# Narrow heads' queries and keys split into bf16 pieces before they are laid out for 32-row heads, and a convolution kernel's products moved within the stage

## The edit

Queries and keys are projected once, unpadded, into one bank. ScalarE and VectorE split that into three bf16 pieces of 128 rows x 512 columns (queries and keys side by side). TensorE then copies the pieces to their places, 32 rows a head, with constant 0/1 matrices in bf16 (three products sum into each place), and VectorE takes the queries and ScalarE the keys out of the banks, two chunks at a time. The rows of maxima use bank 1 in place of bank 0, so the first pass waits for the maximum before it and no longer for the added rows. The ring of key places has four places in place of three. The doublings 0 and 1 of the powers run in the tiled stage, 2 and 3 in the differential stage (before: 0, 1, 2 in the differential stage and 3 in the narrow-head stage); the kernel's products and copies stand beside the second norm of the narrow-head stage, and its ordering transfers stand ahead of and among those of the keys. All beats of the stage are set anew (list left out, but for these: products begin at -2.43 in steps of 0.57, second norm -1.12, projection 9.05, copying products from 12.45, heads from 15.29).

```diff
-    piece = lambda order: np.tile(np.concatenate([np.repeat(order, DH3), np.zeros(32 - 6 * DH3, int)]), 4)
-    pq, pk = piece([1, 1, 2, 1, 2, 3]), piece([1, 2, 1, 3, 2, 1])
-    ones = np.tile((np.arange(32) >= 6 * DH3) & (np.arange(32) < 6 * DH3 + 3), 4)
-    c["later_pieces"] = np.stack([-1 * (pq >= 2), -1 * (pq == 3), ones - 1 * (pk >= 2), -1 * (pk == 3), 0 * ones, ones], 1).astype(np.float32)
+    copies = np.zeros((128, 2, H3 // 4, 3, 128), np.float32)
+    for x, order in enumerate(((1, 1, 2, 1, 2, 3), (1, 2, 1, 3, 2, 1))):
+        for h in range(H3):
+            for n, piece in enumerate(order):
+                for d in range(DH3):
+                    copies[DH3 * h + d, x, h // 4, piece - 1, 32 * (h % 4) + DH3 * n + d] = 1
+    c["copies16"] = (copies.view(np.uint32) >> 16).astype(np.uint16).reshape(128, -1).view(np.float32)
+    of_max = (np.arange(128) % 32 >= 6 * DH3) & (np.arange(128) % 32 < 6 * DH3 + 3)
+    c["key_ones"] = of_max.astype(np.float32)[:, None]
...
             g.load_next(e)
+            g.kernel.move_powers(e)
         @block.gpsimd
         def _(e):
@@ -1722,9 +1728,8 @@
             e.memset(mask16[:, 128:256], 0.0).then_inc(masked, 1)
             e.tensor_copy(mask16[:, 256:W], causal[:, :]).then_inc(masked, 1)
             e.wait_ge(masked, MASKED)
-            for k in (0, 1, 2):
-                for _ in g.kernel.double(e, k):
-                    pass
+            for _ in g.kernel.last_powers(e):
...
-        RING = 3
-        aff, w_q, w_k, w_v, later, w_o, w_1, w_2, cols = (w[n] for n in ("aff", "w_q", "w_k", "w_v", "later", "w_o", "w_1", "w_2", "cols"))
+        RING = 4
+        aff, w_qk, w_v, ones, w_o, w_1, w_2, cols = (w[n] for n in ("aff", "w_qk", "w_v", "ones", "w_o", "w_1", "w_2", "cols"))
+        copies16 = w["copies16"][:, :].bitcast(BF16).rearrange("p (x n i r) -> p x n i r", x=2, n=NC, i=3)
+        SPREAD_BANKS = (1, 2, 3, 0, 1, 2, 3, 1)
...
-                left = sb("left", [128, 2 * NC * T])
-                self.left = left[:, :].rearrange("p (f x n t) -> p f x n t", f=2, x=2, n=NC // 2)
+                mixed = sb("mixed", [128, 2 * 4 * CH * T])
+                self.pt = mixed[:, :].rearrange("p (n j c t) -> p n j c t", n=2, j=4, c=CH)
+                self.pieces = mixed[:, 0:3 * T].bitcast(BF16).rearrange("p (k t) -> p k t", k=3)
+                self.left = mixed[:, 3 * T:5 * T]
...
-                for hf in range(2):
-                    for x, w_x in enumerate((w_q, w_k)):
-                        yield self.half(hf, x, "project")
-                        if hf:
-                            e.wait_ge(*self.rest_done.of(0, x))
-                        else:
-                            e.wait_ge(*self.affine.of(0))
-                        for n in range(NC // 2):
-                            m = e.matmul(self.B[2 * x + n // 2][:, T * (n % 2):T * (n % 2) + T], w_x[:, NC // 2 * hf + n, :], self.xn[:, :], start=True, stop=True)
-                        m.then_inc(self.projected.sem, 1)
+                yield self.at("project")
+                e.wait_ge(*self.affine.of(0))
+                for x in range(2):
+                    m = e.matmul(self.B[0][:, T * x:T * x + T], w_qk[:, x, :], self.xn[:, :], start=True, stop=True)
+                m.then_inc(self.projected.sem, 1)
                 yield self.at("values")
-                e.wait_ge(*self.rest_done.of(0, 3))
+                e.wait_ge(*g.kernel.copied.of(0, 2 * self.z + 1))
                 for ch in range(CH):
                     m = e.matmul(self.B[3][:, D * ch:D * ch + D], self.xn[:, 128 * ch:128 * ch + 128], w_v[:, :], start=True, stop=True)
                 m.then_inc(self.values.sem, 1)
+            def taken(self, i):
+                return (self.q_taken, self.k_taken)[i % 2].of(0, i // 2)
+            def spread_pieces(self, e):
+                for i, bank in enumerate(SPREAD_BANKS):
+                    n, x = 2 * (i // 2), i % 2
+                    yield self.at("spread", b["spread_step"] * i)
+                    if i == 0:
+                        e.wait_ge(*self.left_done.of(0, 1))
+                    if i == 1:
+                        e.wait_ge(*g.kernel.copied.of(0, 2 * self.z))
+                    if i == 2:
+                        e.wait_ge(*self.v_done.of(0))
+                    before = [k for k in range(i) if SPREAD_BANKS[k] == bank]
+                    if before:
+                        e.wait_ge(*self.taken(before[-1]))
+                    for c_ in range(2):
+                        for k in range(3):
+                            m = e.matmul(self.B[bank][:, T * c_:T * c_ + T], copies16[:, x, n + c_, k, :], self.pieces[:, k, T * x:T * x + T], start=k == 0, stop=k == 2)
+                    m.then_inc(self.spread.sem, 1)
...
-                yield self.head(4 * (ck - 2)) if ck > 1 else self.at("heads", -8)
+                yield self.head(4 * (ck - 3)) if ck > 1 else self.at("heads", -12)
                 if ck == 1:
                     e.wait_ge(*self.zeroed.of(0))
-                e.wait_ge(*self.pieces[2 * ck // NC].of(0, 1))
+                e.wait_ge(*self.k_taken.of(0, ck // 2))
...
+                if h % 8 == 0:
+                    e.wait_ge(*self.q_taken.of(0, ck // 2))
                 if h == 0:
-                    e.wait_ge(*self.rest_done.of(0, 2))
-                    e.wait_ge(*self.pieces[0].of(0, 1))
-                elif h == H3 // 2:
-                    e.wait_ge(*self.added.of(0, ck - 1))
-                    e.wait_ge(*self.pieces[1].of(0, 1))
-                elif h % 4:
+                    e.wait_ge(*self.k_taken.of(0, 1))
+                else:
                     e.wait_ge(*self.max.of(0, h - 1))
-                else:
-                    e.wait_ge(*self.added.of(0, ck - 1))
                 if ck and h % 4 == 0:
                     e.wait_ge(*self.key_alone(ck))
                 q, k = self.operands(h)
@@ -1912,8 +1925,9 @@
                 yield self.head(4 * ck + 3) + b["rows"]
                 e.wait_ge(*self.split.of(0, 3 * ck + 2))
+                e.wait_ge(*(self.exp.of(0, 4 * ck - 2) if ck else self.k_taken.of(0, NC // 2 - 1)))
                 for t in range(CH):
-                    m = e.matmul(self.B[0][:, 128 * t:128 * t + 128], self.max_cols[:, ck % 2, t, :, :].rearrange("p a b -> p (a b)"), ident16[:, :], start=True, stop=True)
+                    m = e.matmul(self.B[1][:, 128 * t:128 * t + 128], self.max_cols[:, ck % 2, t, :, :].rearrange("p a b -> p (a b)"), ident16[:, :], start=True, stop=True)
                 m.then_inc(self.rows.sem, 1)
...
-                if h >= 2:
-                    e.wait_ge(*self.exp.of(0, h - 2))
+                e.wait_ge(*(self.exp.of(0, h - 2) if h >= 2 else self.k_taken.of(0, NC // 2 - 1)))
...
-            def pieces_on_scalar(self, e, hf, x):
-                part = self.part(hf, x)
-                yield self.half(hf, x, "first")
-                e.wait_ge(*self.projected.of(0, 2 * hf + x))
-                for n in range(2):
-                    a = e.activation(part[:, 2 * n:2 * n + 2, :], self.B[2 * x + n][:, :].rearrange("p (c t) -> p c t", c=2), ACT.Identity, bias=later[:, 4 + x:5 + x])
-                a.then_inc(self.first.sem, 1)
-                yield self.half(hf, x, "second")
-                e.wait_ge(*self.rest_done.of(0, 2 * hf + x))
-                e.activation(part, self.rest_of(hf, x), ACT.Copy).then_inc(self.second.sem, 1)
-                if hf:
-                    yield self.half(hf, x, "third")
-                    e.wait_ge(*self.second.of(0, 2 + x))
-                    e.activation(self.scaled[:, x, :, :], part, ACT.Copy, scale=later[:, 2 * x + 1:2 * x + 2]).then_inc(self.third.sem, 1)
+            def pieces_on_scalar(self, e):
+                yield self.at("piece0")
+                e.wait_ge(*self.projected.of(0))
+                e.activation(self.pieces[:, 0, :], self.B[0][:, :], ACT.Copy).then_inc(self.piece.sem, 1)
+                yield self.at("piece1")
+                e.wait_ge(*self.left_done.of(0, 0))
+                e.activation(self.pieces[:, 1, :], self.left[:, :], ACT.Copy).then_inc(self.piece.sem, 1)
+            def keys_on_scalar(self, e):
+                for m in range(NC // 2):
+                    yield self.at("keys", 2 * b["spread_step"] * m)
+                    e.wait_ge(*self.spread.of(0, 2 * m + 1))
+                    e.activation(self.k16[:, 2 * m:2 * m + 2, :], self.B[SPREAD_BANKS[2 * m + 1]][:, :].rearrange("p (c t) -> p c t", c=2), ACT.Identity,
+                                 bias=ones[:, :]).then_inc(self.k_taken.sem, 1)
...
-            def rest(self, e, hf, x):
-                yield self.half(hf, x, "rest")
-                e.wait_ge(*self.first.of(0, 2 * hf + x))
-                for n in range(2):
-                    m = e.scalar_tensor_tensor(self.rest_of(hf, x)[:, 2 * n:2 * n + 2, :], self.part(hf, x)[:, 2 * n:2 * n + 2, :], later[:, 2 * x:2 * x + 1],
```

(129 more changed lines are left out.)

## The program it belongs to

```python
# L2_ffn: 32 heads of 4 features
xn = (x - mu) / jnp.sqrt(var + 1e-05) * ln_g + ln_b
q = (xn @ wq).reshape(B, S, H, hd)
k = (xn @ wk).reshape(B, S, H, hd)
v = (xn @ wv).reshape(B, S, H, hd)
att = jnp.einsum('bqhd,bkhd->bhqk', q, k) / np.float32(np.sqrt(hd))
p = jax.nn.softmax(att, axis=-1)
o = jnp.einsum('bhqk,bkhd->bqhd', p, v).reshape(B, S, D) @ wo + x
...
# L3_attn: the kernel of the convolution, found from its parameters alone
l = jnp.arange(length, dtype=jnp.float32)
V = jnp.exp(dtA[:, :, None] * l[None, None, :])
K = 2.0 * jnp.real(jnp.einsum('hn,hnl->hl', Ct, V))
```

## Where the time went without the edit

| | |
|---|---|
| time before, median of 3 runs | 786.52 us (780.87 to 797.23) |
| the profiled execution | 780.9 us |
| span of its slowest core (core 7) | 779.1 us |
| spans of the 8 cores | 774.0 to 779.1 us |
| mean granted TensorE clock, core 7 | 0.944 |
| busy share: TensorE, VectorE, ScalarE, GpSimd | 88%, 74%, 66%, 51% |

### Its profile

How to read it: one execution, slowest core, us unless ns; L and a number is a source line. 1 busy time by engine, 2 the same in 40 slices (tenths; PEclk the granted TensorE clock), 3 DMA queues, 4 the chain that set the end, 5 groups by cost and what they waited for, 6 DMA issues and landing times. The chain is left out here.

```text
span 779.1 us, 19730 instructions; the slowest of 8 cores (774.0 to 779.1 us)
## 1 busy us (share of the span) xinstructions
PE 686.3 (88%) x7753; PEld 482.3 (62%) x7753; DVE 577.2 (74%) x1199; ACT 516.0 (66%) x1156; POOL 401.0 (51%) x524
## 2 busy tenths in 40 slices
PE   6778999999999999999999999766999776999981
PEld 4653677567666765776577568644767554455671
DVE  3657996998799789969995998243669829688267
ACT  3325877787778877777877887555369649477631
POOL 2606874685567557737873685058380076621010
PEclk9998999999999999999999999877899888599995
DMA  8402010114013210601060101030020010500000
GB/s 229 155 15 70 2 50 2 49 40 155 1 49 92 104 46 4 190 5 49 2 192 3 48 27 27 1 109 1 1 89 2 1 71 11 120 17 13 4 6 13
DMA packets 19405, 40.17 MB, mean 52 GB/s; under 512 B 6760, under 2 KB 12904, under 8 KB 17136
## 3 DMA queue, kind: packets, MB, share of 16 engines
q1 hardware_dynamic: 19312, 38.90, 17.2%
HBM read 24.47 MB, written 0.26 MB: 32 GB/s over the span
## 5 line engine op out<-in xcount | busy, mean ns | idle before, releaser
L1032 POOL TENSOR_TENSOR wb_work<-wb_work,wb_tab 128x256 f32<-128x256 f32 x192 | 160.3, 858 | 42.8 <-DVE wb_work L956 42.1
L775 PE MATMUL bank<-wb_w_qkv,wb_ysh 128*128 128x512 f32 x192 | 101.8, 614 | 8.0 <-DVE wb_ysh L1013 4.3
L1037 POOL TENSOR_TENSOR wb_work<-wb_work 128x512 f32<-128x512 f32 x48 | 61.1, 1273 | 61.4 <-DVE wb_work L964 60.6
L1043 POOL TENSOR_TENSOR wb_pr<-wb_pr,wb_den 128x512 f32<-128x512 f32 x48 | 54.2, 1130 | 48.3 <-DVE wb_den L988 48.3
L950 DVE TENSOR_REDUCE wb_ss<-wb_work 128x8 f32<-128x512 f32 x96 | 65.0, 677 | 12.4 <-ACT wb_work L875 12.0
L964 DVE TENSOR_TENSOR wb_work<-wb_work,wb_tab 128x512 f32<-128x512 f32 x96 | 73.2, 763 | 0.4
L875 ACT ACTIVATE wb_work<-bank 128x512 f32<-128x512 f32 x96 | 56.9, 593 | 24.2 <-PE bank L775 23.1
L956 DVE SCALAR_TENSOR_TENSOR wb_work<-wb_rn,bank 128x512 f32<-128x512 f32 x96 | 65.5, 682 | 9.0 <-ACT wb_rn L882 6.8
L781 PE MATMUL bank<-ident,wb_work 128*128 128x128 f32 x384 | 60.1, 279 | 1.7 <-DVE wb_work L969 1.5
L913 ACT ACTIVATE wb_pt<-bank 64x512 f32<-64x512 f32 x96 | 56.4, 588 | 6.8 <-PE bank L818 6.2
L810 PEld LDWEIGHTS bank<-wb_kt,wb_qt 64*32 64x32 f32 x3072 | 45.1, 107 | 19.8 <-ACT wb_kt L890 9.6
(11 more groups left out here) (453 smaller groups left out, 1673.1 us busy)
## 6 DMA issues: line engine op xcount, KB each, us to landing
wb_w_qkv<-in_L_ffn_Wqkv SPq DMA_DIRECT2D x6, 1536.0 KB, 9.0
wb_vs<-wb_v SPq DMA_DIRECT2D x12, 768.0 KB, 5.2
wb_w_o<-in_wb_wo SPq DMA_DIRECT2D x6, 512.0 KB, 9.6
sk_operands<-sk_PQ SPq DMA_DIRECT2D x4, 512.0 KB, 7.5
wb_w<-in_L_ffn_W SPq DMA_DIRECT2D x6, 341.0 KB, 9.7
wb_vs<-wb_v SPq DMA_DIRECT2D x12, 128.0 KB, 5.9
wb_w<-in_wb_w SPq DMA_DIRECT2D x6, 192.0 KB, 9.5
nh_k_heads<-nh_k SPq DMA_DIRECT2D x56, 16.0 KB, 1.8
```

The source lines that it names most:

```text
L775: e.matmul(self.B[n % 2][:, :], self.ysh[:, 128 * t:128 * t + 128], w.w_qkv[:, l % 2, f:f + 512], start=True, stop=True).then_inc(self.qk. ...
L1032: a = e.tensor_tensor(rb[:, :, o:o + 32], hat[:, :, s:s + 32], tab[:, l % 2, 2 * j + 1, t:t + 1, o:o + 32].to_broadcast([128, 8, 32]), ALU ...
L1037: e.tensor_tensor(ra, ra, rb, ALU.add).then_inc(self.rotated[0].sem, 1)
```

## Measured

Run time stayed within half a per cent, up by 0.47%.

| | before | after |
|---|---|---|
| median, 20 runs each, us | 784.67 | 787.81 |
| ratio after to before, 95% interval | | 1.0047 (1.0025 to 1.0068) |
| span of core 7, the slowest in both profiles, us | 779.1 | 787.1 |
| mean granted clock of core 7 | 0.944 | 0.915 |
| differential stage, core 7 / core 0, us | 62.8 / 65.9 | 85.6 / 85.5 |

What follows compares the result with a forecast made beforehand. Three things in the narrow-head stage were taken to hold the end back: the convolution kernel's products, the road to first scores, and the low clock after. 7 + 3 + 4 + 1.5, about 15 us off a 786.5 median: likeliest 768 us, 757 to 780.

Steps and rivals of the forecast that it cites:

- GpSimd has room for the earlier doublings: Tiled stage: GpSimd, 3.48 us busy of 16, can take two doublings of the powers; no cost was counted.
- 7 us off the tail and some 3 put ahead of the projections: Narrow-head stage: convolution kernel's products issued beside the second norm; 7 us off the end, some 3 us added before projections.
- Projections to first scores 12 to 13 us in place of 18.4: Narrow-head stage: unpadded projection, piece passes and copying products shorten this road; gain 5 to 6 us, moved products taking 3.
- From the first scores to the end of the stage: 7 + 4 + 1.5 us less: Narrow-head stage: 7 us from the moved products, 4 from the clock net of copying products, 1.5 from the steady stretch.
- a clock that stays up: Narrow-head stage, 24.6 us after first scores: without idle time before them the clock mostly holds, gaining 9 us, 4 net.
- half of the copying products: Narrow-head stage, after first scores: the other half of the 96 bf16 copying products on TensorE costs 5 us.
- the steady stretch: Narrow-head stage, TensorE busy 42.94 of 45 us: first scores no longer wait for the added maxima, gaining 1 or 2 us.
- The strongest way to the other side: Narrow-head stage: piece chain and queued ring transfers starve TensorE, clock halves, maxima's detour serialises chunks; 800 us; over 2% slower 0.06.

## Afterwards

### Why the prediction was wrong: the loss is in a stage that it did not look at

**The main cause.** The change moves the last and longest doubling of the powers, doubling 3, into the differential stage ahead of the narrow heads, so that GpSimd multiplies there for 26.5 us in place of 15.7. The last part of that runs beside VectorE's operations with two SBUF inputs, and in the four heads concerned those take 0.69 us each in place of 0.37. TensorE, which in the kernel before had 8.00 us of work in each of two windows of 8 us over these heads (core 0, 574 to 590 us), is down to 7.02 and 6.77; the granted clock then falls from 1.00 to 0.50 and stays there for the rest of the stage, more than 50 us. The differential stage takes 85.5 us on core 0 in place of 65.9, and 85.6 in place of 62.8 on core 7; on all eight cores it takes 85.4 to 85.6. With the doublings' move alone put into the kernel before, the same stage took 85.5 us and the kernel some 20 us more. With memsets in place of doubling 3 in the changed kernel, so that GpSimd is as long at work but only writes, the stage took 62.7 us and the kernel 765 to 768 us. So the move of the powers cost some 20 us and the rest of the change gained about as much; together they are 0.5% slower. That the sum comes out so near zero is chance.

**How the 20 us are made.** Most of them are not the contention. With the contention left in place and 84 products that nothing reads added on TensorE, the clock stayed at 1.00 through these heads, the stage took 70.1 us, 15.4 us less with more work, and the kernel 766 to 769 us. The contention itself is about 3.4 us (four heads at 2.96 us in place of some 2.1). The Trainium skill, page "SBUF — State Buffer", section "SBUF: two separate sides", says that VectorE's operations with two SBUF inputs share a port pair with GpSimd's operations that read SBUF, and that this pair "is an exclusive lock, not a bandwidth split". On which operations are hit the trace agrees: 0.37 to 0.69 us under GpSimd's products, no change under memsets, and no change for the reductions from PSUM between them (a median of 0.350 and 0.351 us in the two kernels). The Trainium skill, in the same section, lets the one that starts first keep the pair for the whole instruction while the other is blocked. By that either engine could pay; here VectorE paid some 0.9 us a head and GpSimd some 0.6 us in all. The Trainium skill, page "TensorE: Matmul & The Clock Gate", section "Part 1: The HAM clock gate", says that the clock is set by how busy the array has been. The run with the added products agrees. The rows' busy share does not show it, though: from 600 to 650 us it is 47.48 of 50 us at a clock of 0.50.

**"GpSimd has room for the earlier doublings."** This was the step that failed: the move of the powers was put at nothing and cost some 20 us. It was read from GpSimd's own idle time in the tiled stage (3.48 us busy of 16), and there it was right as far as GpSimd goes: with doublings 0 and 1 in it, it still stood idle for 5.4 to 6.9 us at the end of that stage. But the sum had no term for the stage in between, which now holds doubling 3. The trace of before had the warning: GpSimd's last product ended at 581.6 and VectorE's first two-input pair began at 581.90. The doublings had just the room that they took. With doubling 2 moved into the tiled stage too, so that doubling 3 ends before that pair, the differential stage took 63.9 us and the kernel 769 to 772 us.

**The moved products, "7 us off the tail and some 3 put ahead of the projections".** Right in kind. On core 7 the projections start 12.4 us after the stage does in place of 8.1, so 4.3 us were put ahead; the granted clock over that stretch is 0.85 in place of 1.00, as the stage now begins at the half clock that the stage ahead left (0.50 from 650 to 655 us).

**"Projections to first scores 12 to 13 us in place of 18.4."** Better than said: 9.3 us. TensorE's rows on core 7 of the changed kernel (projection, 48 of the 96 copying products, first scores):

```profile
665.53 1.91 PE L1856 MATMUL bank<-nh_xn,nh_w_qk 128*128 128x256 f32 x8
...
669.45 5.41 PE L1884 MATMUL bank<-nh_mixed,nh_copies 128*128 128x256 bf16 x48 [1.12 <-DVE nh_mixed L2056]
674.79 0.39 PE L1921 MATMUL bank<-nh_k,nh_q 32*128 32x256 bf16 x2
```

The terms that were named, 1.8 us of projection, four passes of 0.63 and 48 products of 0.1, come to 9.1 us, 9.7 with a copy out, and the chain ran at that; the 12 to 13 us held some 3 us with no source, which were not needed.

**From the first scores to the end of the stage: 7 + 4 + 1.5 us less.** 93.2 us became 80.9, a gain of 12.3 where 12.5 were forecast (7 for the moved products, 4 for a clock that stays up, less half of the copying products, and 1.5 in the steady stretch), although the clock had one dip there on core 7 (0.66 from 690 to 700). No run splits it into the three terms. So the narrow-head stage gave 4.3 - 9.1 - 12.3 = -17.1 us on core 7 and -20.5 on core 0, where 15 were forecast.

**"The strongest way to the other side."** The case against the forecast named a fall of the clock, but in the narrow-head stage, from the chain of pieces and the transfers of the key ring. The clock of that stage went up, 0.90 to 0.95 on core 7. The fall came a stage earlier and from another engine.

### What to carry to other kernels

Work that is moved to an idle engine in another stage has a price in that stage: look there for what runs beside it, and for GpSimd's reading operations look for VectorE's operations with two SBUF inputs. One or two us of starved TensorE (7.02 and 6.77 us busy of 8) can take the clock down for the rest of a stage, so the price of a small contention is to be read with the clock of the rows behind it, not from the lengthened instructions alone. And cut a changed kernel's span by stage before judging its parts: here one of +20 and one of -20 us hid behind 0.5%, and placing one doubling a stage earlier still turned the same change into 769 to 772 us.

### What the runs showed of the hardware that was not expected

The half clock outlasts its cause. GpSimd's products end at 594.3 us on core 7, but from 600 to 650 us the clock is 0.50 throughout, with TensorE's rows busy 47.48 of 50 us, nearly without a gap; it came back only in the next stage. In the kernel before the same instructions ran at 1.00 up to the last heads. So at the half clock a stage can look saturated (heads 4.3 us apart) which at the full clock needs some 2.1 us a head.

The contention is paid almost wholly by VectorE. Its difference goes from 0.37 to 0.69 us and its small 128x2 ratio from 0.22 to 0.49, some 0.9 us a head. The 24 products of doubling 3 took 17.2 us beside the first heads (577.07 to 594.26 us on core 7) and 16.6 us in the kernel in which they end before them (571.88 to 588.45 us on core 0), so GpSimd lost some 0.6 us in all, with single products of up to 0.904 us where 0.72 is usual.
